# Twelve products of 512 columns added to a recurrent layer's preparation

### What does this kernel compute?

```python
x = x + mlstm(layernorm(x), ctx, ctx, ...)            # the third of four layers

pos_emb = rpe[hops]                                   # 64 x 64 rows of 128
gate_in = concatenate([q, k, v], -1)                  # q = layernorm(x), k = v = ctx
ig = gate_in @ igate_w.T + igate_b
fg = gate_in @ fgate_w.T + fgate_b                    # -> the decay matrix D
k_hop = einsum('bhvc,vmhc->bhvm', qh, pe)             # q against the positions
qk = einsum('bhsd,bhtd->bhst', qh, k_scaled)
C = (qk + k_hop) * D
```

### What was edited?

Four matrix products of 128 by 128 by 512 are issued after the position rows are turned, and one more after the turn of each of the tiles 0 to 7, ahead of the gate products of the tile before. They multiply the identity by the first 512 columns of `ctxT`, write the bank `ps_c`, signal nothing, and nothing reads their result.

```diff
                 for j in range(16):
                     turn_positions(j)
                 pe.wait_ge(s["w_ready"], 1)
+                for n in range(4):
+                    nc.tensor.matmul(ps_c[:], ident, ctxT[:, 0:512], start=True, stop=True)
 
                 def hop(n):
...
                     if t >= 2:
                         pe.wait_ge(s["xT_ready"], t - 1)
                     nc.tensor.transpose(ps_x[:, t % 2, 0:P], xn[:, t % XR, :], ident).then_inc(s["xT_ps_ready"], 1)
+
+                    if t < 8:
+                        nc.tensor.matmul(ps_c[:], ident, ctxT[:, 0:512], start=True, stop=True)
                     if t >= 1:
                         gate_mm(t - 1)
                 gate_mm(NT - 1)
```

### Where does the old version spend its time?

One profiled execution on the slowest core, in us unless ns is written; L12 is line 12 of the kernel. 1 busy time (PEld: TensorE's weight loads), 2 busy tenths in 40 slices (PEclk: granted clock), 3 DMA queues, 4 the chain that ended last, 5 costly groups with the idle time before them and its releaser, 6 DMA issues. The chain is left out here.

```text
span 939.6 us, 19522 instructions
## 1 busy us (share of the span) xinstructions
PE 785.2 (84%) x7318; PEld 633.2 (67%) x7318; DVE 549.1 (58%) x1378; ACT 408.6 (43%) x885; POOL 357.3 (38%) x404
## 2 busy tenths in 40 slices
PE   6599674987995539999567999399999988978998
PEld 3377562764774539999367845378888866756766
DVE  2477633227895765444561267675655567967963
ACT  2366440215665424443476675332222237754310
POOL 4687154465642656775210055530000026503000
PEclk9699955996998559999776999589999999986999
DMA  9900043111001211111620132000000000000001
GB/s 369 385 10 2 5 128 108 45 31 50 3 2 33 77 31 34 47 48 38 206 87 12 49 104 59 0 1 1 1 1 0 0 1 1 3 2 1 0 6 41
DMA packets 29479, 47.51 MB, mean 51 GB/s; under 512 B 5560, under 2 KB 20812, under 8 KB 28626
## 3 DMA queue, kind: packets, MB, share of 16 engines
q1 hardware_dynamic: 24096, 36.91, 11.3%
q0 software_dynamic: 4864, 8.81, 3.5%
q10 hardware_dynamic: 434, 0.63, 0.2%
HBM read 34.51 MB, written 12.73 MB: 50 GB/s over the span
## 5 line engine op out<-in xcount | busy, mean ns | idle before, releaser
L1991 ACT ACTIVATE l2f_sg<-l2f_ps_g 128x512 f32<-128x512 f32 x64 | 38.2, 599 | 102.9 <-PE l2f_ps_g L190 102.9
L2045 PEld LDWEIGHTS l2f_ps_y<-late_w,l2f_h 128*128 128x128 f32 x512 | 61.9, 191 | 2.4
L2045 PE MATMUL l2f_ps_y<-late_w,l2f_h 128*128 128x128 f32 x512 | 62.1, 275 | 0.0
L1942 DVE SCALAR_TENSOR_TENSOR x<-l2f_ps_y,l2f_gate,x 128x128 f32 (+1 forms) x128 | 37.3, 346 | 36.7 <-PE l2f_ps_y L2045 36.4
L499 POOL MEMSET l3a_vb<- 128x1152 f32 x2 | 2.1, 1096 | 145.6 <-POOLq L118 145.6
L1930 DVE TENSOR_TENSOR l2f_h<-l2f_sg,l2f_ps_u 128x512 f32<-128x512 f32 x64 | 43.6, 686 | 21.2 <-PE l2f_ps_u L190 17.1
L1402 POOL DMA_INDIRECT l1f_rows<-l_rows,l1f_source x40 | 41.5, 1038 | 23.5 <-DVE l1f_source L1525 11.6
L2765 PE MATMUL l2a_ps_k<-l2a_qz,pe_rows 128*64 128x64 f32 x512 | 39.2, 335 | 13.3 <-ACT l2a_khop L2676 8.8
L2944 POOL DMA_INDIRECT pe_rows<-in_rpe,hops x32 | 32.2, 1007 | 46.4 <-issue 27.1
L1411 POOL DMA_INDIRECT l_tokens<-y_rows,where_l x40 | 40.1, 1003 | 24.0 <-DVE y_rows L1569 13.0
L1560 DVE TENSOR_TENSOR l1f_work<-l1f_sg,l1f_ps_u 128x384 f32<-128x384 f32 (+1 forms) x64 | 31.0, 487 | 30.1 <-ACT l1f_sg L1653 27.4
(11 more groups left out here) (510 smaller groups left out, 2321.9 us busy)
## 6 DMA issues: line engine op xcount, KB each, us to landing
l_weights<-in_L_experts SPq DMA_DIRECT2D x1, 6144.0 KB, 29.9
l_weights<-in_L_experts SPq DMA_DIRECT2D x1, 4096.0 KB, 14.8
late_w<-in_L_experts SPq DMA_DIRECT2D x1, 3072.0 KB, 10.4
l_tokens<-pe_rows SPq DMA_DIRECT2D x1, 2048.0 KB, 37.2
l2a_khop<-l_tokens SPq DMA_DIRECT2D x8, 256.0 KB, 4.6
l2a_work<-max_scratch SPq DMA_DIRECT2D x16, 128.0 KB, 3.1
l_slots_in<-pe_rows SPq DMA_DIRECT2D x1, 1290.0 KB, 33.1
late_w<-in_L_experts SPq DMA_DIRECT2D x1, 1152.0 KB, 12.8
```

What stands on the lines that cost most here:

```text
L1942: nc.vector.scalar_tensor_tensor(out=xt, in0=y, scalar=gk, in1=xt, op0=ALU.mult, op1=ALU.add).then_inc(s["x_ready"], 1)
L1991: nc.scalar.activation(sg[:, f % 2, :], ps_g[:, f % 2, :], ACT.Silu).then_inc(s["act_ready"], 1)
L2045: mm = nc.tensor.matmul(ps_y[:, e % 2, r], h[:, e % 2, f, r], w_down(e, f), start=f == 0, stop=f == NF - 1)
```

### How fast was the old version?

| what | value |
|---|---|
| time, median of 3 runs | 941.01 us (941.0 to 941.9) |
| the profiled execution's own time | 941.47 us |
| its span | 939.6 us |
| TensorE (PE) busy | 785.2 us, 84% |
| VectorE (DVE) busy | 549.1 us, 58% |
| ScalarE (ACT) busy | 408.6 us, 43% |
| GpSimd (POOL) busy | 357.3 us, 38% |
| mean granted clock of TensorE | 0.871 |

### Faster or slower?

New time over old: 1.0056, so slower.

| what | before | after |
|---|---|---|
| median of 20 executions each | 941.68 us (935.84 to 952.89) | 945.05 us (939.63 to 956.45) |
| the profiled execution's own time | 941.47 us | 952.77 us |
| its span | 939.6 us | 951.0 us |
| TensorE busy | 785.2 us | 800.2 us |
| ScalarE busy | 408.6 us | 408.5 us |

The ratio of the times is 1.0056, with a 95% interval of 1.0035 to 1.0076: the change makes the kernel slower. By the medians it is 3.4 us (945.05 less 941.68), or 1.0036, at the lower end of that interval, which on 941.68 us spans 3.3 to 7.2 us; single executions of either kernel lie up to 17 us apart, and the ratio leaves the disturbed ones out.

The account below looks back on a forecast made before the run. The prediction took the TensorE turn, ScalarE copy and spread loop as the path; about 2.5 us added, or 5 to 6 us if the clock falls, weighed to 2.9 us more: 943.9 us, range 940.6 to 947.8 us.

Parts of the forecast that it names:

- The four products ahead: Before the first turn: they cost nothing, filling about 4 us of the 5.36 us that TensorE is idle.
- keep the clock up: In 465 to 470: the four products ahead should keep at 2.4 GHz the clock that was at 1.2 GHz.
- priced at 1.1 us: Between turns: each added product takes about 1.1 us; three precede a group's fourth turn, 3.2 us.
- The full clock: In a group's turns: three tiles take 3.18 us at low clock, 1.83 us nearer full; about 1 us back.
- 2.2 us were forecast: At each group's last turn: it comes some 2.2 us later, after the faster clock's gain.
- The first group's slack: First group of tiles: slack takes half the delay; VectorE's next normalising starts about 1 us later.
- 2.5 us were forecast: Both groups together: the first's remaining delay and part of the second's 2.2 us add to about 2.5 us.
- double the price: Between the groups, 3.27 us of idle time may lower the clock; products take twice as long, 5 to 6 us in all.
- The way to the other side: Whole kernel: fuller clock and hidden products give about 939.5 us; faster by over 0.2% had chance 0.10.
- A full clock in the fourth group: Fourth group of tiles: the clock stays full on into it and gives back another 1.2 us.
- waits for ScalarE's copies would hide half of the products: Waits for ScalarE's copies hide half of the added products; with the fuller clock, about 939.5 us.

Follow-up runs that it names:

- second trace of the change: The change run once more with no edit, against its first trace; first turn to first hop product 18.64 us, where the first trace had 17.03 us.
- second trace of before: The kernel before run once more with no edit; first turn to first hop product 15.84 us, where its first trace had 15.83 us.

### Why the prediction held, and where its sizes were off

The forecast was 2.9 us more, since the eight products ahead of turns would delay the path by more than the faster clock gives back. Slower was right, and so was the reason. Eight of the twelve products stand between turns, and ScalarE's spread, which the next TensorE work waits for, starts only after a group's fourth turn. The main cause is shown by two runs: with the same twelve products, but the eight moved to where TensorE waits between the groups, the kernel took 939.4 us beside 941.0 for the kernel before (ratio 0.9976, 0.9943 to 1.0010), against 945.05 beside 941.68 and 1.0056 (1.0035 to 1.0076) for the change; and with two products in place of one between the turns, the stretch from the layer's first turn to its first hop product, which needs the spread tiles, grew from 17.03 to 22.18 us and the median to 947.5 us (1.0061, 1.0026 to 1.0095). In the kernel before that stretch took 15.83 us. The added work as such, and the load that it puts on TensorE, cost nothing that can be measured.

Point by point:

- The four products ahead were to be free. Right: alone they gave 940.0 us beside 941.0 for the kernel before (ratio 0.9975, 0.9938 to 1.0012). In the second trace of the change they took 4.77 us and left no idle time, yet the first turn came no later (13.35 us after the first position row was turned, as in the second trace of before). That they would keep the clock up was wrong for the four alone: they had it at 1.00 at the first turn, but at 0.50 in 465 to 470. With the eight between the turns it stayed up through 480 in one trace of the change and fell for one product in the other.
- A product was priced at 1.1 us, from the length of such an instruction elsewhere. From its start to the next turn it takes 0.86 us at 2.4 GHz. The printed length (1.02 us) overlaps with what follows, so three products are 2.6 us and not 3.2.
- The full clock was to give back about 1 us over three tiles, though the two times set side by side for it (3.18 and 1.83 us) differ by 1.35. It gave more: without the products three tiles would have taken 4.12 less 2.58, 1.54 us, in place of 3.18, so 1.6 us back (with no product between the turns, at full clock, three tiles of the second group took 1.60 us). A group's last turn thus came 0.9 to 1.1 us later against its first, where 2.2 us were forecast.
- The first group's slack was to take half of its delay. It took somewhat more: 1.09 us became 0.40 us at the next group's first turn (7.03 to 7.43 us after the layer's first). The second group's 0.94 us went through but for 0.14. The sum is 1.2 us where the clock stays up; 2.5 us were forecast.
- The clock was to fall in some executions in the gap between the groups and double the price. It did fall in the second trace of the change, in the second group: a product took 1.70 us and the stretch 18.64 us, 2.8 us over before. With the eight between the turns alone, where the first group met the low clock, it was 4.1 us over. The 5 to 6 us forecast for this case were not seen.
- The way to the other side had two parts. A full clock in the fourth group gives about 1 us, but it came in the kernel before too (its two traces differ by 1.0 us from there), so it speaks for neither. That waits for ScalarE's copies would hide half of the products did not come: three tiles of the second group took 4.12 us with them and 1.60 without, 2.52 us more for 2.58 us of products.

The forecast of 2.9 us more lies close to the 3.4 us of the medians, but partly by luck. It weighed 2.5 us with the clock up against 5 to 6 us with the clock down, and both were too high. In the traces the preparation as a whole, to the first score product, is 1.3 us longer (73.1 and 71.9 us) and 2.4 us longer (73.3 and 70.8 us) in the two pairs. Where the other 1 to 2 us of the median lie is open. One trace of the change shows a low clock elsewhere, which made it 4.6 us longer in the second layer and 6.2 us in the last. The first of these lies before any added product in that execution, and the second stands in the trace of the kernel with the four products alone too, so neither can be put down to the eight. A second timing of the change, of ten executions, gave 1.0019 (0.9983 to 1.0054), so the true size may also be nearer to what the preparation shows.

### What carries over to other kernels?

A product put in to keep TensorE's clock up is paid for by whoever waits for the next instruction in that queue: put it behind the last product that another engine is waiting for, not between two of them. Reckon first what the faster clock can give there; here it was 0.5 us per tile, and the product cost 0.86. A product ahead of the first turn or in a later gap cost nothing that could be measured. And price an instruction from its start to the start of the next one, not from its printed length.

### What did the runs show of the hardware?

- At full clock a product of 128 by 128 by 512 in 4-byte floats takes 0.86 us, at half 1.70 us: two records each.
- The hop products (64 columns) hardly feel the clock: 32 records took 2.59 us in before at 0.50 (from 497.84) and 2.53 us in its second trace at 1.00 (from 495.94).
- The clock can fall with TensorE fully busy, on one core: 0.54 in 920 to 935 at 15.00 of 15 us busy, in a stretch that took 6.2 us longer than in before. Two of the eight traces show such a fall in the last layer, the other six none. In one of the eight the clock was also at 0.50 in 240 to 245 with TensorE busy for 5.00 of 5 us, where the other seven had 1.00.
- Which executions have the clock up in a gap differs for the same program: with the change, the second group had 1.00 in one trace and 0.66 at its start in the other. The Trainium skill ("TensorE: Matmul & The Clock Gate", "What's actually happening") says that the same kernel differs from run to run in how many of its first products run at the low clock; the two traces show such a difference in the middle of a program.
